# A two-layer recurrent kernel whose loop over block pairs is written out

## The diff under test

The loop of the engines over pairs of blocks is gone: each engine's program now holds all 33 blocks (-1 to 31), one after another. Each block is built with its number known, so that the counts in waits and the addresses in DRAM are constants, and there is neither a branch nor a register. The order of the work on each engine stays.

```diff
-def run_blocks(engine, emit):
-
-    for b in (-1, 0, 1):
-        emit(known_block(b))
-    with engine.Fori(1, NB // 2 - 1) as i:
-        emit(Block(2 * i, 0, i))
-        emit(Block(2 * i + 1, 1, i))
-    for b in (NB - 2, NB - 1):
+def run_blocks(emit):
+
+    for b in range(-1, NB):
         emit(known_block(b))
...
-            run_blocks(sp, blocks)
+            run_blocks(blocks)
```

More of the change, by code:

```diff
@@ L405, in blocks @@
                     max_of_x(k.b + 2, k.parity)
-            run_blocks(pool, blocks)
+            run_blocks(blocks)
         @block.scalar
@@ L567, in blocks @@
                         read_x(k.b + 2, k.parity, 0)
-            run_blocks(act, blocks)
+            run_blocks(blocks)
             rnn_tanh(T - 2)
@@ L859, in blocks @@
                         unscale_of_x(k.parity)
-            run_blocks(dve, blocks)
+            run_blocks(blocks)
             for r in (T - 2, T - 1):
@@ L1042, in blocks @@
                         rnn_products(k.late_rnn_step(s), first=k.rnn_first and s == 0)
-            run_blocks(pe, blocks)
+            run_blocks(blocks)
             last_products(BT - 1)
```

## What the kernel has to compute

```python
def lstm(x, h0, Wx, Wh, b):                 # Wx, Wh: 512 x 2048
    xz = jnp.einsum('ntd,dk->ntk', x, Wx) + b
    def step(carry, xz_t):
        prev_h, prev_c = carry
        ai, af, ao, ag = jnp.split(xz_t + prev_h @ Wh, 4, axis=1)
        next_c = sigmoid(af) * prev_c + sigmoid(ai) * tanh(ag)
        next_h = sigmoid(ao) * jnp.tanh(next_c)
        return (next_h, next_c), next_h
    ...
def rnn(x, h0, Wx, Wh, b):                  # Wx, Wh: 512 x 512
    xw = jnp.einsum('ntd,dh->nth', x, Wx) + b
    h_next = jnp.tanh(xw_t + h_prev @ Wh)   # one step of the scan
    ...
def reference(x, cond, ...):                # x: 64 x 128 x 512, cond: 64 x 512, float32
    x = x + lstm(x, cond, Wx0, Wh0, b0)
    x = x + rnn(x, cond, Wx1, Wh1, b1)
    return x
```

## The kernel as it stood

| | before |
|---|---|
| time, median of three runs (lowest to highest) | 1877.17 us (1876.12 to 1880.77) |
| profiled execution: its own time is its span | 1879.3 us |
| instructions in the profile | 65,970 |
| TensorE busy with products | 1789.4 us, 95% |
| VectorE busy | 1217.6 us, 65% |
| ScalarE busy | 815.8 us, 43% |
| chain that ended last | PE 90%, DVE 6%, issue 3%, ACT 1% |

### Profiler output for the unedited kernel

One profiled execution on the slowest core, in us unless ns is written; L12 is line 12 of the kernel. 1 busy time (PEld: TensorE's weight loads), 2 busy tenths in 40 slices (PEclk: granted clock), 3 DMA queues, 4 the chain that ended last, 5 costly groups with the idle time before them and its releaser, 6 DMA issues.

```text
span 1879.3 us, 65970 instructions
## 1 busy us (share of the span) xinstructions
PE 1789.4 (95%) x28821; PEld 1694.3 (90%) x28821; DVE 1217.6 (65%) x2695; ACT 815.8 (43%) x1761; POOL 19.4 (1%) x45
## 2 busy tenths in 40 slices
PE   3899999999999999999999999999999999999997
PEld 3889989989899898998989899898998989989996
DVE  6876666666566666666666666566666656666656
ACT  3544434444344443444444434443444434444443
POOL 1000000000000000000000000000000000000000
PEclk9999999999999999999999999999999999999999
DMA  6200000000000000000000000000000000000001
GB/s 204 69 13 13 14 25 24 24 25 2 25 24 24 25 24 2 24 24 25 24 2 24 25 24 24 18 9 25 25 24 25 15 12 25 24 25 13 7 9 36
DMA packets 15900, 48.38 MB, mean 26 GB/s; under 512 B 2244, under 2 KB 2264, under 8 KB 15640
## 3 DMA queue, kind: packets, MB, share of 16 engines
q1 hardware_dynamic: 15560, 44.06, 8.2%
q10 hardware_dynamic: 80, 0.13, 0.0%
HBM read 27.40 MB, written 16.78 MB: 24 GB/s over the span
## 4 chain that ended last, share of the span: by engine, by line
PE 90%; DVE 6%; issue 3%; ACT 1%; POOL 0%; DVEq 0%; POOLq 0%; ACTq 0%
PE ps_proj L875 42%; PE ps_ig L886 9%; PE ps_fo L886 9%; PE ps_ig L887 5%; PE ps_fo L887 5%; PE ps_rnn L886 4%; PE ps_ig L890 3%; PE ps_fo L890 3%; PE ps_rnn L887 2%; PE ps_ig L889 2%; PE ps_fo L889 1%; PE ps_turn L907 1%; PE ps_rnn L890 1%; PE ps_turn L898 1%; PE ps_rnn L889 1%
## 5 line engine op out<-in xcount | busy, mean ns | idle before, releaser
L875 PE MATMUL ps_proj<-x_hi,wx_hi 128*128 128x256 f16 x2016 | 550.5, 273 | 9.9 <-DVE wx_lo L621 9.2
L875 PE MATMUL ps_proj<-x_lo,wx_hi 128*128 128x256 f16 x2016 | 550.5, 273 | 0.0
L875 PE MATMUL ps_proj<-x_hi,wx_lo 128*128 128x256 f16 x2016 | 550.5, 273 | 0.0
L886 PE MATMUL ps_ig<-h_parts,wh_hi 128*128 128x128 f16 x3072 | 367.3, 223 | 44.6 <-issue 39.5
L887 PE MATMUL ps_ig<-h_parts,wh_lo 128*128 128x64 f16 x3072 | 361.5, 196 | 0.0
L886 PE MATMUL ps_fo<-h_parts,wh_hi 128*128 128x128 f16 x3072 | 355.2, 220 | 0.0
L887 PE MATMUL ps_fo<-h_parts,wh_lo 128*128 128x64 f16 x3072 | 351.7, 193 | 0.1
L886 PEld LDWEIGHTS ps_ig<-h_parts,wh_hi 128*128 128x128 f16 x3072 | 293.6, 100 | 47.7 <-issue 44.9
L886 PEld LDWEIGHTS ps_fo<-h_parts,wh_hi 128*128 128x128 f16 x3072 | 288.0, 98 | 0.1
L887 PEld LDWEIGHTS ps_ig<-h_parts,wh_lo 128*128 128x128 f16 x3072 | 279.9, 100 | 0.0
L887 PEld LDWEIGHTS ps_fo<-h_parts,wh_lo 128*128 128x128 f16 x3072 | 274.0, 98 | 0.0
(11 more groups left out here) (128 smaller groups left out, 3659.7 us busy)
## 6 DMA issues: line engine op xcount, KB each, us to landing
x_rows<-in_x SPq DMA_DIRECT2D x64, 256.0 KB, 3.9
out<-arena SPq DMA_DIRECT2D x64, 256.0 KB
arena<-in_Wx SPq DMA_DIRECT2D x5, 1024.0 KB, 10.3
arena<-in_Wh SPq DMA_DIRECT2D x5, 1024.0 KB, 14.2
h_rows<-in_h ACTq DMA_DIRECT2D x1, 128.0 KB, 2.7
bias_rows<-in_b SPq DMA_DIRECT2D x3, 2.0 KB
bias_rows<-in_b SPq DMA_DIRECT2D x1, 4.0 KB
```

The costliest lines, as they stand in the source:

```text
L875: last = nc.tensor.matmul(result, weights[w][:, k, columns:columns + P], moving(v, k), start=(n == 0), stop=(n == len(terms) - 1))
L886: nc.tensor.matmul(whole, hi, both, start=(k == 0), stop=False)
```

## Measured

Run time went down by 2.7%.

The kernel with its blocks written out takes 1827.10 us in the median of four runs (1826.68 to 1828.81), against 1877.17 us before. The ratio is 0.9729, with a 95% interval of 0.9716 to 0.9743: 2.7% faster, 50.1 us.

A forecast was written before the change was run, and what follows sets the result against it. The prediction took TensorE to bound the kernel, with 90% of the chain of waits. From 1877.2 us it took 39.5 us of pauses and 15 us of slow clock, giving 1823 us, between 1814 and 1842.

The forecast's parts named there:

- TensorE bounds the kernel, so its own stream decides: Whole kernel: TensorE carries 90% of the chain of waits, so what counts is whether the change touches its own stream.
- The pauses: Before the first product of a pass: 13 TensorE pauses, 3.03 us each, read as instruction refetch; all 39.5 us go.
- the forecast's way to 1932 us: Rival: pauses come from crossing into new code, at some 31 block borders, 18 more than now; slower, chance 0.04.
- The clock: Behind the loop's pauses the granted clock falls; about 15 us for thirteen, to go since TensorE no longer stops.
- undisturbed blocks: Loop blocks without a pause, 55.16 us each by equal places in successive blocks; 24 take 1323.8 of 1374.9 us.
- The longer program: Instruction queue: 4.11 MB, about 62 bytes per executed instruction, means each pass was already fetched anew; straight code keeps up.
- the 54.5 us forecast: Loop: 39.5 us of TensorE pauses and 15 us of slow clock, both taken off 1877.2 us.

## Review

### Why the prediction was right

**The main cause.** TensorE's own jump back at the end of a pass makes it stand, for 3.03 us in the mean, until a packet of its instruction queue that starts only behind the jump has landed. Thirteen jumps cost 39.5 us of pauses and 14.5 us of low clock behind them, and the written-out program has neither. With the loop put back on TensorE alone the kernel took 1878.3 us, as before the change; with the loop put back on the four other engines alone it took 1828.1 us, as after it. With the loop kept everywhere, but each jump announced by an instruction at the head of its pass, the 13 pauses were gone and the kernel took 1835.3 us. So it is not the branch or the registers that cost, but a fetch that begins too late. In each of the 13 pauses one packet of TensorE's instruction queue, of 16 KB and the only transfer that starts there, begins 0.17 to 0.45 us into the pause, and TensorE starts again 1.66 to 1.70 us after it has landed, however long the pause. That this packet holds the code at the jump's target is read from its place in time; the trace doesn't say what a packet holds.

**TensorE bounds the kernel, so its own stream decides.** Right. VectorE and ScalarE kept their work (1217.6 to 1215.8 us and 815.8 to 819.4 us busy), and what was taken from TensorE's stream came off the end.

**The pauses.** Forecast: 13 pauses of 3.03 us, 39.5 us, all to go. Measured between two equal places of the kernels: 39.6 us less idle time of TensorE. No pause came at the borders of the written-out blocks, so the forecast's way to 1932 us, a pause at each of some 31 borders, did not occur.

**The clock.** Forecast: about 15 us, from the length of passes that pauses and undisturbed blocks did not explain. Measured: 14.5 us less busy time of TensorE for the same 27,148 products. At 7 of the 13 pauses of the kernel before, the granted clock (as a share of full speed) fell to 0.50, for 3.41 us at six of them and 6.83 us at one, each time during the pause or within 1.5 us behind it; else it showed 1.00 between the pauses. That is 27.3 us at half the clock, in which about 13.7 us of work are lost. Behind the pause at 1191.96 us the window of TensorE (stretch and length, busy and count of products, granted clock, DMA share, GB/s) reads:

```profile
1196.00:1200.00 4.00, 4.00 (x53) 0.50 0.02 4
```

In the kernels whose TensorE didn't pause there is no fall in that stretch at all.

**The longer program.** Forecast: no new cost, since the instruction queue's 4.11 MB, spread over the instructions of all engines, meant that the loop's body was fetched anew in each pass. The outcome is right: the queue moved 4.11 MB before and 3.70 MB after, and TensorE stood idle for only 2.2 us of 1669.9. The reading is right for TensorE alone. This queue carries only TensorE's program: it moved 4.11 MB with the loop on TensorE alone and 3.70 MB with the loop on the four others alone. The others' queue moved 0.07 MB where they loop and 0.34 MB where they are written out, so their loops were not fetched anew, and written out they fetch more, at no cost in time.

**The 4 us that are missing.** Forecast 1823 us, measured 1827.1. Of the 54.5 us forecast, 54.1 came off the stretch with the loop. 1.8 us were lost ahead of it: 0.9 us in TensorE's wait for its first turned input (12.0 us against 11.1), and 1.1 us between 60 and 75 us, where the granted clock at 64 to 68 us was 0.63 after and 0.99 before. This is no consequence of the written-out code as far as the profiles show: the same place ahead of the loop stood between 115.3 and 118.0 us in the six kernels that were profiled, and with TensorE written out and the others looping it was 116.5 us. The remaining 2.3 us lie between traces and medians: the two profiled executions are 52.4 us apart and the medians 50.1, and the kernel before alone varied from 1876.1 to 1880.8 us, so a sum drawn from one trace and taken from the median can be off by that much.

### What to carry to other kernels

Look in front of the first instruction of a loop's body for idle time that the profile puts down to nothing ("issue"), once for each jump back (3.03 us each here), and there for a packet of the engine's instruction queue that starts with it (here 0.17 to 0.45 us into the pause). Not every loop has them: here TensorE's passes were fetched anew at each jump, and the loops of the four other engines fetched nothing from 270 to 1770 us. On TensorE, the engine that sets the end here, such pauses counted in full (39.5 us of them, 39.6 us less idle time), and they were worth more than their own length, since TensorE's clock fell at 7 of the 13 (14.5 us less busy time); what they cost on an engine with time to spare is not shown here. The sum is the number of jumps times the pause, and the passes' surplus over undisturbed blocks gives the clock's part. Write out that engine (1828.1 us here with the other four engines still looping), or announce the jump (`hint_back_edge` of the loop) where the program must stay short (1835.3 us here, with a new cost behind the loop).

### What the runs showed that was not expected

- Which pauses are followed by a fall of the clock isn't told by their length. In the kernel before, a pause of 2.77 us had one behind it and one of 3.19 us had none; with the loop over two blocks on TensorE alone it was 8 of 13, and with a loop over four blocks 6 of 6.
- The pause itself is not a constant: 2.77 to 3.27 us in the kernel before, and 2.86 to 4.00 us with the loop over four blocks, with a mean of 3.42 us. Fewer jumps thus saved less than their share. In all 32 pauses of the three kernels whose TensorE loops unannounced, TensorE starts again 1.66 to 1.78 us after the packet that starts in the pause has landed; what varies is when that packet starts and how long it takes. The two of about 4 us follow another packet that had started some 0.6 us earlier, and their own took 2.04 and 2.12 us in place of 0.93 to 1.39.
- Announcing the jump moved a cost to behind the loop: a pause of 1.74 us of TensorE and one of 2.68 us of VectorE, in blocks that had none in the other kernels. With the waits and the low clock (0.58 at 1796 to 1800 us) that followed, 6.7 us are lost behind the loop against the written-out kernel, and 1.5 us at the announced jumps themselves.
